# An attention and routed feed-forward block: buffer clears, a transposition and routing moved to earlier places

**Profile.** How to read it: one execution, slowest core, us unless ns; L and a number is a source line. 1 busy time by engine, 2 the same in 40 slices (tenths; PEclk the granted TensorE clock), 3 DMA queues, 4 the chain that set the end, 5 groups by cost and what they waited for, 6 DMA issues and landing times.

```text
span 244.2 us, 5383 instructions
## 1 busy us (share of the span) xinstructions
PE 223.1 (91%) x1743; PEld 159.8 (65%) x1743; DVE 163.4 (67%) x421; ACT 173.1 (71%) x442; POOL 140.9 (58%) x188
## 2 busy tenths in 40 slices
PE   7899788898589979999999999998999999999973
PEld 7446565465356546686599999996567666665432
DVE  4678855658659899657777767676766577763503
ACT  8357567688547746786678776778587797888861
POOL 8780789452316888872425454645635857864640
PEclk9999979999979999999999999999999999999998
DMA  6910000687973483629101111012953110104101
GB/s 187 377 34 23 17 8 1 100 81 155 136 198 107 101 122 94 211 74 236 30 13 34 34 35 43 32 37 76 218 93 84 39 46 4 35 11 133 44 0 46
DMA packets 31513, 20.44 MB, mean 84 GB/s; under 512 B 13072, under 2 KB 28560, under 8 KB 31488
## 3 DMA queue, kind: packets, MB, share of 16 engines
q1 hardware_dynamic: 29728, 17.43, 31.7%
q0 software_dynamic: 1248, 2.57, 3.5%
q10 hardware_dynamic: 512, 0.13, 0.3%
HBM read 9.74 MB, written 5.13 MB: 61 GB/s over the span
## 4 chain that ended last, share of the span: by engine, by line
PE 72%; ACT 7%; DMA 7%; DVE 4%; SPq 3%; issue 3%; POOL 2%; ACTq 0%; DVEq 0%
PE ps L564 15%; PE ps L580 13%; PE ps L541 11%; PE ps L641 8%; PE ps L653 8%; DMA qst<-mT 6%; SPq L414 3%; ACT probs L1140 3%; PE ps L699 3%; PE ps L503 2%; PE ps L499 2%; POOL xn L1370 1%; PE ps L659 1%; PE ps L515 1%; DMA qst<-qhl 1%
## 5 line engine op out<-in xcount | busy, mean ns | idle before, releaser
L1140 ACT ACTIVATE probs<-ps 128x256 f32<-128x256 f32 (+1 forms) x256 | 98.9, 446 | 42.0 <-PE ps L564 39.7
L816 DVE TENSOR_REDUCE mneg<-ps 128x1 f32<-128x320 f32 (+1 forms) x192 | 91.7, 529 | 37.8 <-PE ps L541 36.8
L564 PE MATMUL ps<-qst,kst 97*128 97x256 f32 (+1 forms) x256 | 89.1, 367 | 5.1 <-DMA qst<-mT 4.2
L564 PEld LDWEIGHTS ps<-qst,kst 97*128 97x128 f32 x256 | 48.2, 193 | 41.0 <-ACT probs L1140 22.0
L541 PE MATMUL ps<-kst,qst 96*128 96x320 f32 (+2 forms) x256 | 65.1, 305 | 1.7 <-DVE mneg L816 0.5
L1345 POOL TENSOR_SCALAR_AFFINE_SELECT probs<-probs 128x512 f32<-128x512 f32 x48 | 31.4, 654 | 38.7 <-ACT probs L1140 38.2
L541 PEld LDWEIGHTS ps<-kst,qst 96*128 96x128 f32 x256 | 45.9, 194 | 7.1 <-DVE mneg L816 2.6
L580 PE MATMUL ps<-probs,vp 128*32 128x256 f32 (+1 forms) x512 | 48.0, 450 | 0.7 <-POOL probs L1351 0.5
L1351 POOL TENSOR_SCALAR_AFFINE_SELECT probs<-probs 128x512 f32<-128x512 f32 x48 | 31.1, 647 | 14.8 <-ACT probs L1140 14.6
L1356 POOL DMA_INDIRECT f_dram<-ysb,dest x23 | 22.4, 975 | 25.2 <-DVE ysb L927 25.2
L641 PE MATMUL ps<-zT,pool_ws 128*128 (+1 forms) x184 | 24.5, 276 | 0.3 <-ACT khl L1198 0.3
(11 more groups left out here) (144 smaller groups left out, 246.1 us busy)
## 6 DMA issues: line engine op xcount, KB each, us to landing
wall<-in_w_ffn_dram SPq DMA_DIRECT2D x8, 514.0 KB, 5.0
qst<-qhl SPq DMA_DIRECT2D x84, 32.0 KB
kst<-khl SPq DMA_DIRECT2D x9, 256.0 KB, 6.7
xn<-in_x_dram SPq DMA_DIRECT2D x8, 256.0 KB, 3.1
z_dram<-pool_ws SPq DMA_DIRECT2D x1, 1483.5 KB, 11.4
pool_ws<-z_dram SPq DMA_DIRECT2D x1, 1483.5 KB, 7.8
zrow<-f_dram SPq DMA_DIRECT2D x4, 256.0 KB, 4.1
wall<-in_b_dram SPq DMA_DIRECT2D x1, 512.0 KB, 5.9
```

The lines of the kernel that those rows point to most:

```text
L564: nc.tensor.matmul(ps[:, st_bank(n), 0:P * (hi - lo)], kst[0:97, b % 2, g, P * kt:P * (kt + 1)], qst[0:97, u % QRING, P // QB * lo:P // QB ...
L816: nc.vector.tensor_reduce(dst, src, AX.X, ALU.max, negate=True).then_inc(s_max, 1)
L1140: nc.scalar.activation(probs[:, t % RING, j, 0:P * (hi - lo)], ps[:, st_bank(n), 0:P * (hi - lo)], ACT.Exp, scale=SCALE).then_inc(exp_done, 1)
```

**Starting point.**

- median of 3 executions: 248.35 us
- lowest and highest: 246.76 and 255.54 us
- the profiled execution's own time: 245.95 us
- its span: 244.2 us
- TensorE matmul (PE) busy: 223.1 us (91%)
- VectorE (DVE) busy: 163.4 us (67%)
- ScalarE (ACT) busy: 173.1 us (71%)
- GpSimd (POOL) busy: 140.9 us (58%)
- chain that ended last: PE 72%, ACT 7%, DMA 7%, DVE 4%, SyncE's queue 3%

**Reference program.**

```python
xn = _layernorm(x, axis=-1)
q, k, v = (heads(Wq), heads(Wk), heads(Wv))              # from xn
attn = jnp.einsum('bhqd,bhkd->bhqk', q, k) * SCALE
attn = softmax(jnp.where(abs(i - j) <= 128, attn, -inf))
s = einsum('bhqk,bhkd->bhqd', attn, v) @ Wo.T
aff = xn @ centroids.T
assign = jnp.argmax(aff, axis=1)                          # expert e of a token
alpha = sigmoid(max(aff))
h = relu(layernorm_e(xn) @ w1[e].T + b1[e])
ye = xn + h @ w2[e].T + b2[e]
g = silu(alpha * ye + (1 - alpha) * xn)
x + s * g
```

**Patch.**

- The clear of `z_dram` is issued by SyncE's queue behind the third of the early weight loads instead of behind unit 0's query and key placements; GpSimd makes the zeroed tile first of all in its prologue.
- Six of the eight experts' weights are loaded in the prologue instead of four.
- `vp` is filled by VectorE instead of GpSimd, and ScalarE clears the second pair of `qst` whole in its prologue, where the clear was in four parts up to step 1. VectorE, not ScalarE, copies the first transposed batch.
- The last batch's statistics, normalisation and transposition (`turn_x(3)`) come ahead of step 0; the transposition was a task in step 0. The affinities move from step 1 to step 0, and their transposition from step 6 to step 1.
- The routing stages run in steps 5 to 11 instead of 7 to 14, and the sends of the tokens begin at step 12 instead of 15, six in four steps instead of seven.

```diff
     FFN_AT = STEPS // 2
-    ROUTE_AT = (7, 8, 9, 11, 12, 13, 14)
-    PREFIX_AT = 10
-    SEND_AT = 15
-    VALUES_AT = (7, 26, 38)
+    ROUTE_AT = 5
+    PREFIX_AT = ROUTE_AT + 2
+    SEND_AT = ROUTE_AT + 7
+    VALUES_AT = (6, 26, 38)
     NORMS_AT = 3
     TABLES_AT = 17
-    SENDS = (2, 2, 2, 1)
-    SENT_AT = SEND_AT + 8
-    EARLY_WEIGHTS = 4
+    SENDS = (2, 1, 1, 2)
+    SENT_AT = SEND_AT + 10
+    EARLY_WEIGHTS = 6
+    CLEAR_BEHIND = 3
     DIRECT = 2
...
             continue
-        for at, kind in ((0, "x_turn"), (1, "affinity"), (6, "aff_turn")):
-            if t == at:
-                tasks.append((t, kind, 0))
+        if t in (0, 1):
+            tasks.append((t, ("affinity", "aff_turn")[t], 0))
         if t == PREFIX_AT:
...
             for w in range(EARLY_WEIGHTS):
+                if w == CLEAR_BEHIND:
+                    sp.wait_ge(pre_made, 2)
+                    sp.dma_start(z_dram.rearrange("(j p) r -> p j r", p=P), zs).then_inc(z_cleared, 16)
                 load_weights(w)
...
                 if pair < QRING // 2:
-                    sp.wait_ge(qst_zero[pair - 1], (1, 4)[pair - 1])
+                    sp.wait_ge(qst_zero, pair)
                 else:
...
                     place_q(u // 2 + 2)
-                if u == 0:
-                    sp.wait_ge(pre_made, 2)
-                    sp.dma_start(z_dram.rearrange("(j p) r -> p j r", p=P), zs).then_inc(z_cleared, 16)
                 if u == 2:
-                    for w in range(EARLY_WEIGHTS, E - 2):
-                        load_weights(w)
                     sp.dma_start(wall[:, :, O_B2:WW], b2.partition_broadcast(P)).then_inc(w_in, 16)
...
             def turn_x(b):
-                dst = bank((0, 1, PV, MISC)[b])
+                dst = bank((0, 1, PV, PV)[b])
                 if b >= 1:
...
                     pe.wait_ge(kd_done, 2)
+                if b == 3:
+                    pe.wait_ge(xnT_done, 3)
                 for c in range(QT):
...
                     mm = nc.tensor.transpose(dst[:, P * c:P * (c + 1)], xn[:, QT * b + c, :], ident[:])
-                mm.then_inc(misc_full if b == B - 1 else xnT_full, 1)
+                mm.then_inc(xnT_full, 1)
...
                     pe.wait_ge(v_done, 1)
-                    pe.wait_ge(xnT_done, B - 1)
+                    pe.wait_ge(xnT_done, B)
                 elif kt == 0 and g == 0:
...
                 dst = bank(MISC)
-                if kind == "x_turn":
-                    turn_x(B - 1)
-                    return
                 if kind == "max_t":
...
                     pe.wait_ge(small_in, 16)
-                    pe.wait_ge(xnT_done, B - 1)
+                    pe.wait_ge(xnT_done, B)
                     for b in range(B):
...
             task("max_t", 0)
+            turn_x(3)
             for n in range(ITEMS, first_item(0)):
...
             nc.vector.memset(ones_b[:], 1.0).then_inc(consts_set, 1)
+            nc.vector.memset(vp[:], 2.0).then_inc(vp_set, 1)
+            dve.wait_ge(vp_set, 1)
+            nc.vector.memset(vp[:, 0:2 * QT * H // 2 * VB].rearrange("p (n t w) -> p n t w", t=3, w=VW)[:, :, 1, :], 0.0
+                             ).then_inc(vp_set, 1)
             def first_moments(b):
...
                                     ).then_inc(hmask_made, 1)
+            dve.wait_ge(xnT_full, 1)
+            nc.vector.tensor_copy(xnT[:, 0:S], bank(0)).then_inc(xnT_done, 1)
             first_moments(2)
+            first_moments(3)
             dve.wait_ge(hmask_made, 1)
...
             direct_k_low(3, bank(1))
-            first_moments(3)
             maxima(ITEMS)
...
                         maxima(n)
-                if t in ROUTE_AT:
-                    routing(ROUTE_AT.index(t))
+                if ROUTE_AT <= t < ROUTE_AT + 7:
+                    routing(t - ROUTE_AT)
                 if t >= TABLES_AT:
...
                 act.wait_ge(xnT_full, b + 1)
-                nc.scalar.activation(xnT[:, S * b:S * (b + 1)], bank((0, 1, PV)[b]), ACT.Copy).then_inc(xnT_done, 1)
+                nc.scalar.activation(xnT[:, S * b:S * (b + 1)], bank((0, 1, PV, PV)[b]), ACT.Copy
+                                     ).then_inc(xnT_done, 1)
...
-            def clear_q(pair, part, parts):
-                n = 8 * S // parts
-                dst = qst[:, 2 * pair:2 * pair + 2, :, :, :].rearrange("p u s j q -> p (u s j q)")[:, n * part:n * (part + 1)]
-                nc.scalar.activation(dst, oneF[:, 0:1].broadcast_to([P, n]), ACT.Copy, scale=0.0
-                                     ).then_inc(qst_zero[pair - 1], 1)
+            def clear_q(r):
+                dst = qst[:, 2 * r:2 * r + 2, :, :, :].rearrange("p u s j q -> p (u s j q)")
+                nc.scalar.activation(dst, oneF[:, 0:1].broadcast_to([P, 8 * S]), ACT.Copy, scale=0.0
+                                     ).then_inc(qst_zero, 1)
             act.wait_ge(consts_set, 1)
-            clear_q(1, 0, 1)
-            turned_x(0)
+            clear_q(1)
+            clear_q(2)
             direct_q_high(0, bank(4))
...
             place_m(0)
-            for part in range(2):
-                clear_q(2, part, 4)
+            turned_x(3)
             for t in range(END + 1):
...
                         place_m(1)
-                if t in (0, 1):
-                    clear_q(2, 2 + t, 4)
                 if t == NORMS_AT:
...
                     second_norm(c)
-                if t == ROUTE_AT[1]:
+                if t == ROUTE_AT + 1:
                     act.wait_ge(amax_done, 1)
...
-            nc.gpsimd.memset(vp[:], 2.0).then_inc(vp_set, 1)
-            pool.wait_ge(vp_set, 1)
-            nc.gpsimd.memset(vp[:, 0:2 * QT * H // 2 * VB].rearrange("p (n t w) -> p n t w", t=3, w=VW)[:, :, 1, :], 0.0
-                             ).then_inc(vp_set, 1)
-            pool.wait_ge(vp_set, 2)
-            nc.gpsimd.memset(raw(kst[96:97, 0, :, :]), 1.0).then_inc(kst_ones, 1)
-            pool.wait_ge(kst_ones, 1)
-            first_rstd(0)
-            first_rstd(1)
-            first_rstd(2)
-            norm(1)
-            norm(2)
-            first_rstd(3)
-            norm(3)
             nc.gpsimd.memset(zs[:, :, 0:D], 0.0).then_inc(pre_made, 1)
...
             pool.wait_ge(pre_made, 2)
+            first_rstd(0)
+            pool.wait_ge(rstd_done, 1)
+            nc.gpsimd.memset(raw(kst[96:97, 0, :, :]), 1.0).then_inc(kst_ones, 1)
+            pool.wait_ge(kst_ones, 1)
+            first_rstd(1)
+            first_rstd(2)
+            norm(1)
+            first_rstd(3)
+            norm(2)
+            norm(3)
...
                 link(nc.gpsimd.memset(before[:], 1.0))
```

More of the change, by code:

```diff
@@ L253, in build @@
         vp_set = sem("vp_set")
-        qst_zero = [sem(f"qst_zero{pair}") for pair in (1, 2)]
+        qst_zero = sem("qst_zero")
         kst_ones = sem("kst_ones")
@@ L819, in task @@
                 m = number[kind, arg]
-                if kind in ("x_turn", "max_t", "affinity", "aff_turn", "on_turn", "values") or (kind == "wo" and arg < B - 1):
+                if kind in ("max_t", "affinity", "aff_turn", "on_turn", "values") or (kind == "wo" and arg < B - 1):
                     return
@@ L1161, in task @@
                     nc.scalar.activation(mT[:, arg % 2, :], src[0:4 * QT, 0:P], ACT.Copy).then_inc(misc_empty, 1)
-                elif kind == "x_turn":
-                    act.wait_ge(misc_full, m + 1)
-                    nc.scalar.activation(xnT[:, S * (B - 1):S * B], src, ACT.Copy).then_inc(misc_empty, 1)
                 elif kind == "values":
```

**Effect.** The edit saved 3.8% of the run time.

The changed kernel takes 238.06 us (median of 4 executions, 237.83 to 238.63), where the kernel before takes 248.07 us (median of 4). The ratio is 0.9617, with a 95% interval of 0.9573 to 0.9661: it is 3.8% faster. The medians are 10.0 us apart; by the ratio it is some 9.5 us. The profiled spans are 236.3 and 244.2 us, 7.9 us apart. All ratios and the medians of the experiments leave out executions that ran long at a low granted clock; the 248.07 us has one of them in it, of 255.54 us, and is 247.80 us without it.

What follows compares the result with a forecast made beforehand. Up to the feed-forward block TensorE was taken to set the pace, busy 91% of the span. Savings of 3.2 + 1.9 = 5.1 us from 248.35 us gave 243.2 us, expected between 239.5 and 247.5.

Steps and rivals of the forecast that it cites:

- The wait for unit 3's row of maxima: At unit 3's start: TensorE's wait for a row sent during the scatter-buffer clear goes, counted in full at 3.2 us.
- The prediction's sum: Whole kernel: 3.2 us for unit 3's row plus 1.9 us for the early delays, 5.1 us saved.
- The last batch: Early steps: 1.8 us wait for its normalisation plus 1.05 us clear, less 0.9 us taken back, leaving 1.9 us.
- the 1.05 us: Early steps: ScalarE's last clear of the query buffer, ahead of the affinities' copy and unit 1's maxima, counted as saved.
- the 0.9 us: Ahead of the first query and key parts: VectorE's earlier statistics and the aggregation take back this much.
- The opposite outcome that was named: Unit 0 starts up to 7 us later behind the clear and two weight loads; about 250 us, slower given 0.06.
- What was rightly counted as nothing: Moved affinity work and routing: work that TensorE and VectorE still do, so no gain was counted.
- The other wait for a row of maxima: TensorE's remaining wait for maxima besides unit 3's, 1.0 us, expected to stay as it was.

**Why the gain was larger than predicted.**

**The main cause.** Two parts of the change make the kernel faster: the clear of the scatter buffer issued in the prologue, and the last batch made ready ahead of step 0. With these two alone the kernel before takes 238.68 us, against 238.06 us with the whole change, and 246.26 us (248.07 us in the first measurement) before; by the profiles they are 8.16 us ahead at step 31, halfway through the 64 attention steps, and the whole change 8.07 us. The first takes away a wait of TensorE of 3.2 us and the second one of 1.8 us, and each the stretch at half clock behind its wait.

**The wait for unit 3's row of maxima: right.** The prediction counted 3.2 us in full, for a row that was sent while the clear was moving and that step 12, unit 3's first, waits for. The row took 7.4 us to land before and 2.1 us after, and step 11 shortened by 6.06 - 2.79 = 3.27 us. Before, the clear landed at 67.7 us and the row 0.4 us later; in each of the four traces with the clear at its old place the row landed 0.2 to 0.5 us behind it. The Trainium skill, in "DMA: Bandwidth & Descriptors", section "Issuing engines are not separate DMA queues", says that transfers issued by different engines run on the same DMA engines and interleave; the 7.4 us beside 2.1 us agree with it; that the row lands just behind the clear is shown by the traces alone.

**The step that failed: a wait was priced by its idle time alone.** The prediction's sum, 3.2 + 1.9 = 5.1 us, has no term for what TensorE does after a wait. In the kernel before the granted clock was 0.50, 1.2 GHz, from about 31 to 34 us and from about 68.4 to 71.8 us, just after TensorE had been idle for 1.8 and 3.2 us. Behind the second wait, steps 12 and 13 took 5.90 us before and 66.41 - 62.09 = 4.32 us after; with the wait filled by useless matmuls they ran at full clock in 4.52 us. With the clear put back the wait was 2.3 us, the clock stayed at full speed, and they took 4.33 us, so it is the clock and not the wait that lengthens them. The fall cost some 1.4 us there. Steps 11 to 13 together came to gain 4.27 us with the clear moved alone, the same on top of the last batch's part, and 4.85 us in the whole change, not 3.2. The Trainium skill, in "TensorE: Matmul & The Clock Gate", section "HAM oscillation — how this bites in real kernels", says that a wait for a transfer can throttle the clock, so that the work behind it starts slow; the two stretches agree with it, but the 2.3 us wait was followed by none.

**The last batch: the right wait, the wrong sum.** The prediction counted 1.8 us of waiting and 1.05 us for ScalarE's clear of the query buffer, less 0.9 us for VectorE's earlier statistics. With the last batch alone moved, all steps from the second on came 3.8 us earlier, with step 0 only 0.16 us later, although that clear stayed where it was. So the 1.05 us were not needed for the gain and the 0.9 us were not the price of it: the statistics found VectorE idle, which had waited 1.50 us there before. What had been left out is again the clock, at 0.50 for some 3 us of matmuls: from the last score of step 0 to step 2 they took 4.33 us before and 3.31 us with the last batch moved. The four transposes are the rest, 0.9 us at the clock they met in step 0 and 0.6 us in the prologue. In the whole change 2.79 us of this gain were left at step 11.

**What took some back.** In the changed kernel step 0 starts 1.77 us later. Some 1.3 us of that is not VectorE's statistics but GpSimd's fill of one row of the keys, 1.80 us, which now runs while VectorE normalises the first batch: 2.48 us instead of 1.11 us. The Trainium skill, in "SBUF — State Buffer", section "SBUF: two separate sides", says that GpSimd and a VectorE instruction in a mode that takes two ports share a pair of ports, which the first of them locks for its whole instruction while the other blocks. One of the four instructions took 1.906 us, and with the fill behind them all four took 1.12 us, which agrees; no row names VectorE's mode. Taking the overlap away brought unit 0's row of maxima out 1.28 us earlier, but did not pay, since TensorE then waited 1.38 us for that row.

**The opposite outcome that was named.** The prediction's way to a slower kernel was that the clear and two more weight loads, still moving, would delay unit 0's row. The mechanism is there, but by the weights: with GpSimd's fill moved, the row was issued at 24.28 us and kept TensorE until 29.32 us, where the next unit's row landed in 1.8 us. The clear, which takes 17.1 us to land in the prologue and 11.4 us at its old place, had landed at 22.9 us; the last two weight loads landed at 25.0 and 27.7 us. That these loads held the row up is read from the overlap, and no run took them away alone. In the changed kernel the delay is hidden behind other work of TensorE; uncovered it cost 1.38 us, not 7.

**What was rightly counted as nothing.** Without the moved routing, affinities, sends, weight loads and clears on ScalarE the kernel is as fast as with them (238.68 and 238.06 us; 8.16 and 8.07 us ahead at step 31). At the start they do act: step 2 takes 36.26 - 33.43 = 2.83 us with them and 35.98 - 32.18 = 3.80 us without, and step 0 starts 1.20 us later with them. The two nearly cancel. The other wait for a row of maxima, left as it was, is 0.7 us after and was 1.0 us.

**What stays open.** The profiles differ by 7.9 us and the times by some 9.5 us. The profiled execution before took 245.95 us, the others 246.76 to 248.35 us. Later executions of the kernel before, of 244.39 to 247.97 us, had a mean clock of 0.972 to 0.989, and those of the changed kernel 0.992 to 0.997, so longer slow stretches are the likely rest; for the three of 246.76 to 248.35 us the clock is not known. Beside the later ones the changed kernel's 238.06 us is 6.3 to 9.9 us less: the gain's size in time is known no closer than that. Why the clock fell behind a wait of 1.8 us and not behind one of 2.3 us stays open too.

**What to carry to other kernels.**

Price a wait of TensorE with the windows behind it: where the granted clock is at half after the wait, the steps there belong to its price. Look for a large transfer that nobody needs soon and that is in flight when a small, urgent one is issued; here issuing the large one where no urgent one follows took the wait away, though it then landed more slowly. When work moves into an idle stretch of one engine, look at what the engine beside it does in the same microsecond.

**What was not expected of the hardware.**

The length of a slow stretch is not fixed: about 3.4 us behind the 3.2 us wait before, some 13.6 us behind a 1.8 us wait in a profiled execution of the kernel with the last batch alone moved, none behind a 2.3 us wait in the run with the clear put back. A 1.80 us fill of a single partition by GpSimd stretched a VectorE instruction that takes 0.34 us without it to 1.906 us. And the clear, behind loads of weights, took 17.1 us in the prologue against 11.4 us in the middle of the kernel, with little harm: moved there alone (15.9 us) it let step 0 start 0.40 us later.
